# Slots named in three stages, and the last batch's work spread over the first slots

### What does this kernel compute?

```python
x = x + gnn(layernorm(x), adj, Wq, Wk, Wv)      # x: (32, 256, 256) float32
x = x + ffn(layernorm(x), Wg, bg, W1, W3, W2)   # 8 experts, the 2 best of each token

def gnn(n, adj, Wq, Wk, Wv):
    q, k, v = n @ Wq.T, n @ Wk.T, n @ Wv.T
    rel = adj.T[None] * einsum('bnd,bmd->bnm', q, k)
    rel = rel / norm(rel, axis=2, keepdims=True)
    return einsum('bnm,bmd->bnd', rel, v)

def ffn(x, Wg, bg, W1, W3, W2):                 # hidden width 512
    gates = softmax(top_2(x @ Wg + bg))         # zero for the other six
    return sum(gates[:, e] * ((silu(x @ W1[e]) * (x @ W3[e])) @ W2[e]) for e in range(8))
```

### What was edited?

Naming has three stages, for pairs 0 to 24, 25 to 40 and the rest, from the first 16, the first 24 and all batches; entries of the last two groups are stored one per slot and not two. Slot 0's second up products and slot 1's transposes stand ahead of the last mix on TensorE; slot 2's gathers are issued ahead of the last norm's power on GpSimd; the last batch's variance, normalization, logits and routing are distributed over slots 0 to 4. The Silu table is loaded two steps ahead by an activation whose result is not read. The raw expert weights are loaded two per batch step and not one. In a single slot VectorE and ScalarE treat the previous slot's h first, and VectorE makes the second weight remainder after the gating and the token remainder. VectorE's wait for added results reaches one slot further back in pairs, with eight columns of scatter indices. Cut to its core:

```diff
             for k in range(LAST_STEP + 1):
...
-                if k + 1 < RAW_LOADS:
-                    load_raw(k + 1)
+                for n in range(2 * k + 1, min(RAW_LOADS, 2 * k + 3)):
+                    load_raw(n)
...
-            for k in range(LAST_STEP):
-                if k == LAST_STEP - 1:
-                    pool.wait_ge(rel_done, BATCHES)
-                    first_gathers(slot(Index(1)))
+            for k in range(LAST_STEP - 1):
                 store_group(k, 0)
                 if k == 0:
-                powers(k)
+                if is_batch(k - 2):
+                    norm_power(k)
+                variance_powers(k)
                 if k == LAST_STEP - 4:
                     first_gathers(slot(Index(0)))
                 store_group(k, 1)
                 if k == ROUTE + EARLY * GROUP + 4:
-                    name_slots(SA, 0, range(EARLY))
-            powers(LAST_STEP)
+                    name_slots(0)
+            pool.wait_ge(rel_done, BATCHES)
+            first_gathers(slot(Index(1)))
+            variance_powers(LAST_STEP - 1)
+            pool.wait_ge(xgt_done, 1)
+            first_gathers(slot(Index(2)))
+            store_group(LAST_STEP - 1, 0)
+            norm_power(LAST_STEP - 1)
+            store_group(LAST_STEP - 1, 1)
             store_group(LAST_STEP, 0)
             store_group(LAST_STEP, 1)
-            pool.wait_ge(byslot_done, 1)
-            pool.iota(slot_free[:, :], [[1, HALVES]], base=0, channel_multiplier=0,
-                      allow_small_or_imprecise_dtypes=True).then_inc(slotfree_made, 1)
             def expert_step(s):
                 later, prev = slot(s + 2), slot(s - 1)
-                if later.real:
+                if s.is_step(STORED_STEP):
+                    for q in range(2):
+                        pool.wait_ge(xn2_stored[q], BATCHES // 2 * 16)
+                        pool.wait_ge(x1_stored[q], BATCHES // 2 * 16)
+                if later.real and not s.is_step(0):
                     wait(pool, xgt_done, s.value(1, 1))
                     for t in range(later.halves):
                         gather(later, t)
+                if s.is_step(1):
+                    variance_powers(LAST_STEP)
                 if prev.real:
                     for t in range(prev.halves):
                         add(prev, t)
                 if is_late(s):
-                    late(s, 0)
-                    late(s, 1)
-                if s.is_step(NAME_B):
-                    for q in range(2):
-                        pool.wait_ge(xn2_stored[q], BATCHES // 2 * 16)
-                        pool.wait_ge(x1_stored[q], BATCHES // 2 * 16)
-                    name_slots(SB, 1, range(EARLY, STORED))
+                    late(s)
+                if s.is_step(2):
+                    name_slots(1)
+                if s.is_step(NAME_LAST):
+                    name_slots(2)
 
             slot_steps(pool, expert_step)
             pool.wait_ge(y_added, 16 * HALVES)
...
+                if k == LAST_STEP - 3:
+
+                    act.activation(unread[:, :], ones_col[:, :], ACT.Silu).then_inc(silu_loaded, 1)
                 if is_batch(f):
...
             def expert_step(s):
                 this, prev, nxt = slot(s), slot(s - 1), slot(s + 1)
                 if s.is_step(0):
-                    act.wait_ge(mix_done, BATCHES)
-                    act.wait_ge(norm_done, BATCHES)
-                    act.wait_ge(sqsum_ready, BATCHES)
+                    act.wait_ge(v_done, BATCHES)
+                if prev.real and prev.halves == 1:
+                    round_h(prev, 0)
                 split = nxt.real and not s.is_step(0)
                 if split:
                     read_expert(nxt)
                     split_up(nxt, 0)
-                if prev.real and prev.halves == 1:
-                    round_h(prev, 0)
                 for b in range(this.halves if this.real else 0):
                     silu(this, b)
                     if split and b == 0:
                         split_up(nxt, 1)
                 if s.is_step(0):
+                    transposed(nxt)
                     normalize2(BATCHES - 2)
+                    norm_squares(LAST_STEP - 1)
+                    act.wait_ge(mix_done, BATCHES)
+                    act.wait_ge(sqsum_ready, BATCHES)
+                if s.is_step(1):
                     variance2(BATCHES - 1)
-                if s.is_step(1):
+                if s.is_step(3):
                     normalize2(BATCHES - 1)
                 if this.real and this.halves == 2:
                     round_h(this, 0)
-                if nxt.real:
+                if nxt.real and not s.is_step(0):
...
             def expert_step(s):
                 this, prev, nxt, later = slot(s), slot(s - 1), slot(s + 1), slot(s + 2)
                 split = nxt.real and not s.is_step(0)
-                if s.is_step(1):
-                    logits(LAST_STEP)
-                if later.real:
+                if later.real and not s.is_step(0):
                     gather_no(later)
+                if prev.real and prev.halves == 1:
+                    rest_of_h(prev, 0)
                 if split:
                     read_expert(nxt)
                     split_up(nxt, 0)
-                if prev.real and prev.halves == 1:
-                    rest_of_h(prev, 0)
-                if split:
-                    split_up(nxt, 1)
+                    if this.real and this.halves == 2:
+                        split_up(nxt, 1)
                 for b in range(this.halves if this.real else 0):
                     gated(this, b)
                 if this.real:
-                    wait(dve, y_added, added_until(this))
+                    wait(dve, y_added, slot(s - 3).half().value(16) if this.halves == 2 else added_until(this))
                 if is_late(s):
-                    for u in range(2):
-                        i = late_number(s, u)
-                        wait(dve, late_stored[i.place(4)], i.rounds(4) * 16)
+                    i = late_number(s)
+                    wait(dve, late_stored[i.place(4)], i.rounds(4) * 16)
                 if nxt.real:
                     transposed(nxt)
+                if s.is_step(0):
+                    first_residual(LAST_STEP - 1)
+                if split and not (this.real and this.halves == 2):
+                    split_up(nxt, 1)
                 if this.real and this.halves == 2:
                     rest_of_h(this, 0)
                     rest_of_h(this, 1)
                 if this.real:
                     scatter_no(this)
                 if s.is_step(LATE_FIRST):
+                    dve.wait_ge(gate_ready, TOP_K * (GROUPS - 1))
+                    dve.wait_ge(id_ready, GROUPS - 1)
+                    dve.wait_ge(rowu_ready, GROUPS - 1)
+                if is_late(s):
+                    late_no(s)
+                if s.is_step(0):
+                    plan_pairs(1, 2)
+                if s.is_step(1):
+                    variances(LAST_STEP)
+                    for n in range(5):
+                        route(last - 1, 3, n)
+                if s.is_step(2):
+                    logits(LAST_STEP)
+                    for j in range(2):
+                        for n in range(4):
+                            route(last, j, n)
+                if s.is_step(3):
+                    for n in range(4):
+                        route(last, 2, n)
+                if s.is_step(4):
+                    for n in range(5):
+                        route(last, 3, n)
+                if s.is_step(5):
+                    plan_rest(0)
+                    plan_rest(1)
+                if s.is_step(6):
+                    plan_rest(2)
+                    name_tokens(1)
                     dve.wait_ge(gate_ready, TOP_K * GROUPS)
                     dve.wait_ge(id_ready, GROUPS)
                     dve.wait_ge(rowu_ready, GROUPS)
+                    dve.wait_ge(experts_ready, 2)
+                if s.is_step(NAME_LAST):
+                    plan_rest(3)
+                if s.is_step(NAME_LAST + 1):
+                    plan_rest(4)
+                if s.is_step(NAME_LAST + 2):
+                    name_tokens(2)
+                    dve.wait_ge(experts_ready, 4)
 
...
                 if k == LAST_STEP - 1:
                     up_products(slot(Index(0)), 0)
+                    up_products(slot(Index(0)), 1)
+                    pe.wait_ge(rel_ready, BATCHES)
+                    transpose_x(slot(Index(1)))
...
             def expert_step(s):
                 this, prev, nxt = slot(s), slot(s - 1), slot(s + 1)
...
-                if this.real:
-                    if not this.first:
-                        up_products(this, 0)
+                if this.real and not this.first:
+                    up_products(this, 0)
                     up_products(this, 1)
-                if nxt.real:
-                    if s.is_step(0):
-                        pe.wait_ge(rel_ready, BATCHES)
```

(180 more changed lines are left out.)

144 lines of the change are left out of this document (71 added, 73 removed).

### What did one profiled run look like?

The page is one execution under the profiler, slowest core; times in us unless marked ns, Lnnn a source line. Parts: engine busy times, 40 slices in busy tenths (PEclk is TensorE's granted clock), DMA queues, the critical chain, the costliest instruction groups (busy, mean ns, idle before and its releaser), DMA issues.

```text
span 931.7 us, 21747 instructions
## 1 busy us (share of the span) xinstructions
PE 877.5 (94%) x6762; PEld 844.8 (91%) x6763; DVE 617.8 (66%) x1418; ACT 591.0 (63%) x1174; POOL 595.9 (64%) x490
## 2 busy tenths in 40 slices
PE   9999999899859999999999999999999999999883
PEld 8999999789859999999999999999999999777773
DVE  5778877587656886656666666666666666677771
ACT  4788777567655655556556656666665656666661
POOL 2225878578865688888866666676766666554442
PEclk9999999999988999999999999999999999999998
DMA  7466999765322344444433333333333333322222
GB/s 227 160 197 173 163 188 160 149 103 102 73 68 48 45 60 54 56 55 57 57 62 63 56 63 51 62 54 59 62 55 62 53 61 50 54 46 45 45 45 23
DMA packets 66843, 76.03 MB, mean 82 GB/s; under 512 B 10963, under 2 KB 58210, under 8 KB 66784
## 3 DMA queue, kind: packets, MB, share of 16 engines
q0 software_dynamic: 30160, 35.69, 26.2%
q1 hardware_dynamic: 36624, 39.61, 18.7%
HBM read 39.87 MB, written 35.40 MB: 81 GB/s over the span
## 4 chain that ended last, share of the span: by engine, by line
PE 41%; DMA 10%; issue 8%; DVE 5%; ACT 2%; DVEq 2%; POOL 1%; POOLq 0%; ACTq 0%
PE bank_m L1470 13%; PE bank_v L1470 12%; DMA out<-y,kept 10%; PE bank_x L1470 7%; PE bank_g L1470 6%; PE bank_r L1521 2%; DVE h_lo L1409 1%; DVE h_rows L1396 1%; PE bank_g L1643 1%; DVEq L983 1%; POOL out L682 1%; ACT up_hi L771 1%; DVE xgt_lo L1259 1%; DMA xg<-tokens,kept 1%; ACT y L910 0%
## 5 line engine op out<-in xcount | busy, mean ns | idle before, releaser
L682 POOL DMA_INDIRECT out<-y,kept x135 | 251.8, 1865 | 172.5 <-ACT y L910 77.4
L988 DVE TENSOR_TENSOR up_lo<-up_raw,up_hi 128x1024 fp32r<-128x1024 f32 x156 | 190.7, 1225 | 131.0 <-ACT up_hi L771 128.7
L671 POOL DMA_INDIRECT xg<-tokens,kept x135 | 145.7, 1079 | 40.9 <-issue 36.3
L771 ACT CAST up_hi<-up_raw 128x1024 fp32r x156 | 162.7, 1043 | 6.3 <-issue 4.2
L1470 PE MATMUL bank_m<-w_hi,h_hi 128*128 x540 | 159.9, 296 | 1.6 <-DVE h_lo L1405 1.6
L1470 PE MATMUL bank_m<-w_lo,h_hi 128*128 x540 | 153.5, 284 | 0.0
L1470 PE MATMUL bank_m<-w_hi,h_lo 128*128 x540 | 153.3, 284 | 0.0
L910 ACT ACTIVATE y<-bank_m,kept 128x256 f32<-128x256 f32 x135 | 64.0, 475 | 104.4 <-PE bank_m L1470 100.1
L1470 PE MATMUL bank_v<-xgt_hi,up_hi 128*128 128x256 f32 x456 | 129.3, 283 | 0.0
L1470 PE MATMUL bank_v<-xgt_lo,up_hi 128*128 128x256 f32 x456 | 129.1, 283 | 0.0
L1470 PE MATMUL bank_v<-xgt_hi,up_lo 128*128 128x256 f32 x456 | 129.0, 283 | 0.0
(11 more groups left out here) (203 smaller groups left out, 2417.6 us busy)
## 6 DMA issues: line engine op xcount, KB each, us to landing
x_in<-in_x SPq DMA_DIRECT2D x32, 256.0 KB, 6.7
out<-x SPq DMA_DIRECT2D x32, 256.0 KB, 5.1
tokens<-xn SPq DMA_DIRECT2D x32, 256.0 KB
up_raw<-in_w SPq DMA_DIRECT2D x16, 512.0 KB, 13.9
w_raw<-in_w SPq DMA_DIRECT2D x8, 512.0 KB, 5.3
xg<-tokens,kept POOLq DMA_INDIRECT x135, 2.9
out<-y,kept POOLq DMA_INDIRECT x135, 3.9
table<-kept,kept POOLq DMA_INDIRECT x96
```

The source lines that it names most:

```text
L671: pool.indirect_dma_start(xg[:, q, :], None, tokens_dram[0:rows, :], bass.IndirectOffsetOnAxis(gather_id[:, q:q + 1], 0)) \
L682: pool.indirect_dma_start(out[:, :], bass.IndirectOffsetOnAxis(scatter_id[:, q:q + 1], 0), y[:, q, :], None, compute_op=ALU.add).then_inc( ...
L771: act.copy(up_hi[s.no.place(2)][:, n, :, :].rearrange("p c n -> p (c n)"), up_raw[:, bass.ds(at + n * E * WEIGHTS, WEIGHTS)]).then_inc(uph ...
L988: dve.tensor_tensor(up_lo[q][:, n, :, :].rearrange("p c n -> p (c n)"), up_raw[:, bass.ds(at + n * E * WEIGHTS, WEIGHTS)], up_hi[q][:, n, ...
```

### How long did it take before?

| | |
|---|---|
| median of 3 runs | 934.14 us (933.78 to 936.91) |
| profiled execution | 933.89 us, span 931.7 us |
| TensorE busy | 877.5 us (94%) |
| VectorE busy | 617.8 us (66%) |
| ScalarE busy | 591.0 us (63%) |
| GpSimd busy | 595.9 us (64%) |
| TensorE busy, 260 to 270 and 270 to 280 us | 4.09 and 4.67 of 10.00 us |
| TensorE busy, 600 to 700 us | 100.00 of 100.00 us |
| TensorE busy, 860 to 932 us | 52.85 of 72.00 us |

### What was predicted before the run?

TensorE was taken to set the pace, so its idle time at the passage and in the singles is paid at the end. 934.1 - 11 - 2 - 10 - 2 + 1.5 = 910.6, said as 910 us, range 901 to 921.

### Faster or slower?

Change in run time: -4.1%.

The changed kernel takes 896.1 us, the median of 4 runs (894.82 to 897.87), against 933.96 us (4 runs); the ratio is 0.9591, 95% interval 0.9563 to 0.9619. The profiled execution, the slowest of the four with 897.87 us, spans 896.1 us, 35.6 us less than the 931.7 us before.

A forecast was written before the change was run, and what follows sets the result against it.

The forecast's parts named there:

- the passage from batches to slots: Between batches and slots: 11 of TensorE's 13.6 us of waits, for the token remainder and slot 2's gather, would go.
- the single slots: Slots at the end: moving the second weight remainder behind the gating ends TensorE's waits for gated rows, counted 10 us.
- the weight loads: In the batches: loading weights two per step moves traffic away from 120 to 180 us, counted 2 us.
- the spread work: Third naming and routing spread over slots 0 to 6: a cost of 1 to 2 us, 1.5 in the sum.
- The forecast's way to slower: Early loads stretch some eight batch steps by 2 us each; with singles' and naming waits, near 940 us; slower 0.06.
- The pairs were taken as full: In the pairs TensorE was said to be full before and after the change; the sum has no gain there.
- the clock term: Behind the passage's waits: clock granted at 0.73 for ten microseconds; most of 2.7 us should return, counted 2 us.

### Why the forecast had the direction and missed the size

The forecast was 910 us, in a range from 901 to 921; the kernel takes 896.1 us. Its sum had terms for the passage from batches to slots, the single slots (128 tokens each, slots 57 to 77), the weight loads and the spread work; none of the gains came out as counted, and the pairs (slots of 256 tokens), which gained second most, had no term. By the two traces the passage gave 8.1 us less than the 11.5 us counted and the rest 20.2 us more; that errors of both signs partly cancelled, and left the total nearer than its parts, is luck.

The main cause of the gain lies in the single slots, 14.75 of the 35.6 us by the two traces: VectorE no longer makes the second remainder of the next slot's weights (the low part of a split operand) ahead of the gated rows, for which TensorE waits next. With that one order put back the kernel took 910.95 us, slots 57 to 77 took 117.62 us again where the changed kernel takes 102.28, and TensorE's 19 waits for the gated rows were back, 12.4 us. The forecast named this mechanism and counted 10 us. It was the size that failed: the term was the sum of the waits listed, 0.6 us each, and a slot went from 5.77 to 4.87 us, 0.9 us. Matmul ends are modelled, and a part of the loss stood in no wait: over these slots TensorE's idle time fell from 11.68 to 1.48 us, and its busy time for the same 622 matmuls at the same clock from 105.35 to 100.80 us. The distance between equal events of two slots shows the whole.

Two weight loads per batch step were counted at 2 us and gave 6.84 us by the last batch. With one load per step put back the kernel took 905.04 us and the last batch came 6.2 us later, with the DMA share from 120 to 180 us at 1.01 and not 0.60. The mechanism, traffic moved out of this window, was right and the size failed: the term was half of the 4.4 us that TensorE idled from 120 to 180 us, and the whole loss arose by the end of that window. The 24th batch was rounded at 178.10 us before and at 170.90 now, 7.20 us earlier, and behind it the lead stayed near that, 6.84 us at the last. TensorE made 419 matmuls in the 60 us before and 457 now, so here too a part of the loss stood in busy time. Just ahead of that rounding ScalarE had waited 4.87 us for the store of the normalized tokens, one of the transfers that shared the queue with the weight loads. The forecast's way to slower, that more loads early would stretch the batches, did not come true: the first 60 us carried 263 GB/s where it allowed 194, and the rounding of each of the first 15 batches came within 0.25 us of before. By its own figures, 1.8 MB at 194 GB/s, a step would have taken 9.3 us and not 7.9, which is 1.4 us more and not 2.

The pairs were taken as full, and nothing was counted for them. That step was wrong for slots 9 to 25, which gained 8.53 us. It holds from 600 to 700 us, where TensorE is busy throughout; from 400 to 500 us the kernel before was busy 97.13 of 100 us, and the forecast had no term for that. GpSimd was the limit there: two adds of results, two gathers and two late entries (table entries of the last two groups of batches) of a slot took 10.01 us in one turn of the trace before, with no more than 0.31 us between any two, against the 9.07 us that a pair needs on TensorE. With two entries per slot put back, which also brings the last naming (the lookup of the slots' tokens in the sorted table) back among these slots, they lost 5.0 us and the kernel took 904.54 us; 2.8 us of that were lost ahead of the naming. With VectorE's nearer wait for added results put back alone they lost nothing and it took 895.44 us. That holds although the trace before names those adds as what VectorE waited for: with two entries and the farther wait, VectorE waits 2.3 us for them from 338 to 475 us in place of 25.6, and the slots are still longer. The other 3.5 us of the 8.53 were not isolated. By the Trainium skill (Perfetto Trace Analysis, "DMA Instruction — SWDGE (GPSIMD)"), such a row of GpSimd ends when the descriptors are written and not when the data has moved. The trace agrees so far that the end of the row is not the landing: the add issued at 855.29 us of the trace after has a row of 1.58 us, and in the chain of work it lands 3.68 us after its issue.

The passage was counted at 11 us of waits and 2 us of clock, less 1.5 us for the spread work, and gave 3.39 us up to slot 9. Here the failing step was to take waits for gone because what caused them had been moved. One wait grew, from 1.20 to 2.7 us, that for the relations of the last batch but one, at 236.07 us: VectorE makes the planning of the second stage, seven small operations from 236.51 to 238.01 us, right ahead of them. Behind the wait the clock stood at its lower level (1.2 GHz), 0.50 from 240 to 244 us, after TensorE had been busy 1.31 of the 4 us from 236 to 240. That is read from the trace and was not tried. Another is the 4.4 us for slot 2's token remainder: VectorE waits 4.79 us for the last norm's power, a short operation of GpSimd, ScalarE 4.80 us for VectorE, and the power stands on GpSimd behind slot 2's gathers. With the power moved ahead of them the kernel took 898.59 us, and TensorE waited 4.8 us for slot 3's gather in place of the token remainder; that gather stands on GpSimd behind slot 2's gathers and eight table entries, which all start later when the power goes first. So the passage is held by two things of about the same lateness, and the run that removed one gained nothing. Three more waits, of 0.8 to 1.2 us at 291, 311 and 331 us, 2.9 us together, fall among the first slots, which took over the routing and the second naming; no run isolates them. Nor did the clock term come in this trace: from 266 to 282 us the granted clock was 0.79 where it had been 0.71, and the drop from 236 to 250 us, 0.76, is new. In the run with the nearer wait, where that drop is missing, the passage took 103.23 us, 6.6 us less than before; so about half of what the passage can give seems to hang on the clock of the single execution.

The last 3.09 us, from slot 77 to the end, were not forecast. Of these, 2.3 us lie behind the last add, from its issue at 922.19 us to 931.7 before, at 888.90 to 896.1 after. With two entries per slot put back this stretch took 9.4 us again, and 7.2 to 7.3 us with any of the other parts alone put back or moved; so it goes with that part of the change, and why is not shown.

Put back one at a time, the three parts cost 14.9, 8.9 and 8.4 us against 896.1 us, 32 us together, of a gain of 37.9 us. By the traces some 3 us of the cost of the weight loads fall among the single slots, without a known cause, and 3.5 us of that of the entries lie behind slot 77.

### What carries over to other kernels?

Size a gain by the distance between equal events of neighbouring steps, not by the sum of listed waits; here 0.9 us a slot stood behind waits of 0.6. An average of an engine over a stage hides a stretch with another limit: where busy time falls below full, look at which engine there runs with only its shortest gap between instructions (here 0.3 us on GpSimd), even one that only issues transfers. And where two late things hold the same consumer, removing one shows only the other: follow both before counting a wait as gone.

### What did the runs show of the hardware that was not expected?

After the same wait of 2.7 us at the passage the granted clock was 0.76 from 236 to 250 us in the changed kernel and 1.00 in the run with the nearer wait, whose instructions up to there are the same. First that window of the changed kernel, then that of the run with the nearer wait:

```profile
236.00:250.00 14.00, 11.31 (x63) 10.40 (x63) 8.12 (x37) 7.31 (x22) 9.02 (x11) 0.76 0.19 58
```

The other run:

```profile
236.00:250.00 14.00, 11.60 (x88) 11.12 (x88) 10.30 (x37) 10.04 (x25) 10.04 (x11) 1.00 0.35 77
```

The second holds 88 matmuls and not 63; slot 0's first up product came 3.8 us earlier there (243.56 against 247.39 us), 0.9 of which it had at the last batch's rounding. With the second weight remainder put back, which changes nothing up to there, the clock of this window was 0.76 too, and with two late entries per slot, which change nothing up to there either, 1.00. The passage went with it: 106.4 us in both traces with 0.76, 104.9 and 105.2 us in two with 0.88 (one weight load per step; two entries and the nearer wait), 103.2 and 103.5 us in these two with 1.00. Differences of 2 to 3 us in total between single traces of these kernels therefore say nothing of the edit.

The add of 128 rows to the output took GpSimd between 1.55 and 2.66 us in the trace before; no run tells why it varies.
